# A graph-attention and mixture-of-experts kernel: a new order in its front, bias rows in bf16 parts, and an overflow step taken into the loop

### What is the reference?

```python
def _L0_gnn_ref(x, ...):                      # x: layer-normalised rows
    h = (x @ W.T).reshape(n, 8, 64)
    e = leaky_relu(sum(h[src] * a_src) + sum(h[dst] * a_dst), 0.2)
    e = e * (1.0 + et_emb[edge_type]) * edge_weight[:, None]
    alpha = softmax of e over the edges of each target node (max at least 0)
    out = zeros.at[dst].add(h[src] * alpha) + x
    return layernorm(out) * ln_gamma + ln_beta
def _L0_ffn_ref(x, ...):                      # x: layer-normalised rows
    w, idx = top_k(sigmoid(x @ Wg.T + bg), 2);  cw = w / w.sum(), per expert
    nx = layernorm(x)
    h1 = (nx * gamma[e] + beta[e]) @ W1[e] + b1[e]      # 512 -> 256, e = 0..63
    h3 = (nx * gamma[e] + beta[e]) @ W3[e] + b3[e]
    y = sum over the token's two experts of cw * (silu(h1) * h3) @ W2[e] + cw @ b2
    z = (silu(nxs @ Ws1 + bs1) * (nxs @ Ws3 + bs3)) @ Ws2 + bs2,  nxs = nx * gs + bs
    return y + z
x = x + _L0_gnn_ref(layernorm(x), ...);  x = x + _L0_ffn_ref(layernorm(x), ...)
```

### What was edited?

- ACT loads W first, then x, then the attention vectors as eight contiguous rows of 128; TensorE turns these into eight columns in PSUM (`pe_attn`), from which VectorE fills `ablk`. TensorE waits for all six small loads ahead of that.
- The casts of the edge rows and their turn on TensorE move behind the statistics of x and behind V.
- ACT copies `dext` and makes the first one-hot key piece ahead of the table copies; VectorE makes key piece 0 before, and the tile words and counts behind, the run boundaries. The products for the group starts (`segment_ends`) and what VectorE does with them (`segments`) move behind group 0 of the selection, the packing behind group 1, and one register load goes behind each of the groups 2 to 16.
- `b1` and `b3` are loaded three times into 96 partitions (six loads behind the shared weights), and split by VectorE into three bf16 parts (`bias_high`, `bias_low`, around the last two `best_two`). In `up` the float32 bias product becomes one of bf16, over 96 rows. 
- The overflow counts are taken in pairs 2 to 4 instead of before the pairs. The first overflow step becomes a 33rd step of the loop (NJ = 33), run always, with 64 slots; its expert is read from a register, SP loads its weights behind those of the last pair. The loop at the end runs over the steps that are left: none on this input.

```diff
+            act.dma_start(W_sb[:, :, :], W.rearrange("(t p) d -> p t d", p=P)).then_inc(s("w_in"), 16)
...
-            act.dma_start(attn[:, 0, :], a_src.rearrange("h d -> (h d)").rearrange("(t p) -> p t", p=P)).then_inc(s("small_in"), 16)
-            act.dma_start(attn[:, 1, :], a_dst.rearrange("h d -> (h d)").rearrange("(t p) -> p t", p=P)).then_inc(s("small_in"), 16)
+            for side, a in enumerate((a_src, a_dst)):
+                act.dma_start(attn[side * A:side * A + A, :], a.rearrange("h d -> (h d)").rearrange("(t p) -> t p", p=P)
+                              ).then_inc(s("small_in"), 16)
...
+            pe.wait_ge(s("small_in"), 96)
+            T(ps[:, 2, 0:2 * A], attn[:, :], 2 * A).then_inc(s("pe_attn"), 1)
...
-            words = [v.value_load(wword_i[0:1, n:n + 1], min_val=0, max_val=1 << 24) for n in range(NWORD)]
...
+            def load_word(n):
+                words.append(v.value_load(wword_i[0:1, n:n + 1], min_val=0, max_val=1 << 24))
...
+                if g == 0:
+                    segments()
+                if g == 1:
+                    pack_words()
+                if 2 <= g < NWORD + 2:
+                    load_word(g - 2)
...
+            def bias_high():
+                v.wait_ge(s("sh_in"), 16 * 9)
+                link(v.tensor_copy(bt[:, :, :], bst[:, :, :]))
+                link(v.tensor_tensor(bst[:, :, :], bst[:, :, :], bt[:, :, :], ALU.subtract))
+
+            def bias_low():
+                v.tensor_copy(bt[EH:2 * EH, :, :], bst[EH:2 * EH, :, :])
+                link(v.tensor_copy(bmid[low_rows, :, :], bst[low_rows, :, :]))
+                link(v.tensor_tensor(bst[low_rows, :, :], bst[low_rows, :, :], bmid[low_rows, :, :], ALU.subtract))
+                v.wait_ge(s("cmat"), 3)
+                link(v.tensor_scalar(cmat[:, :, :], cmat[:, :, :], above[:, 0:1], None, ALU.subtract))
+                link(v.tensor_copy(bt[low_rows, :, :], bst[low_rows, :, :]))
...
-                pe.matmul(ps[:, 2 + k, :], sel[:, k, :], bb1[:, :], start=True, stop=False, skip_group_check=True)
+                for n, (row, half) in enumerate(biases):
+                    pe.matmul(ps[:, 2 + k, :], sel[0:3 * EH, row, :], bt[:, half, :], start=(n == 0), stop=False, skip_group_check=True)
...
-            sp.wait_ge(s("pe_y"), NPAIR - 1)
...
+            sp.wait_ge(s("pe_up"), NPAIR - WB + 1)
+            e = load_over(slice(0, 1), NPAIR % WB, w13_landed[NPAIR % WB])
+            sp.wait_ge(s("pe_y"), NPAIR - WB + 1)
+            load_over_down(e, NPAIR % WB, w2_landed[NPAIR % WB])
+            sp.wait_ge(s("pe_y"), NJ - 1)
...
-            for j in range(NPAIR + 1):
-                if j < NPAIR:
+            for j in range(NJ + 1):
+                if j < NJ:
...
-                    up(j % 2, j % WB, 2, "pe_up")
-                    if j + 1 < NPAIR:
+                    up(j % 2, j % WB, rows_of(j) // TS, "pe_up", [(j % 2, 2 * j // EH)] if j < NPAIR else [(0, 0), (1, 1)])
+                    if j + 1 < NJ:
```

More of the change, by code:

```diff
@@ L626, in hot_dst @@
                 act.activation(k, k, ACT.Relu, bias=ones[:, 0:1], scale=-1.0).then_inc(s("hot_dst"), 1)
+            act.wait_ge(s("dx_in"), 48)
+            act.copy(dext[:, :], dext_i[:, :]).then_inc(s("dx_f"), 1)
             act.wait_ge(s("emb_done"), 1)
             hot_dst(0)
+            for n in range(NSH):
+                act.wait_ge(s("pe_tab"), n + 1)
+                c0, c1 = 512 * n, min(512 * n + 512, NPAD)
+                act.copy(tabT[:, c0:c1], ps[0:2 * H, (3, 6, 7)[n], 0:c1 - c0]).then_inc(s("act_tabT"), 1)
             hot_dst(1)
@@ L804, in _ @@
             o.then_inc(s("pe_v"), 1)
+            pe.wait_ge(s("erow_f"), 1)
+            for k in range(4):
+                b, col = 4 + k // 2, (k % 2) * NC
+                T(ps[:, b, col:col + P], erowf[:, 0, k, :])
+                o = T(ps[:, b, col + P:col + NC], erowf[0:NC - P, 1, k, :], NC - P)
+            o.then_inc(s("pe_erow"), 1)
             def turn_x(t):
@@ L1250, in sum_sides, with pack_words @@
                 summed.append(chain[0])
+            def pack_words():
+                by_word = witem[:, :].rearrange("p (n j) -> p j n", j=WPW)
+                link(v.tensor_copy(wword[:, :], by_word[:, WPW - 1, :]))
+                for j in range(WPW - 2, -1, -1):
+                    link(v.scalar_tensor_tensor(out=wword[:, :], in0=wword[:, :], scalar=16.0, in1=by_word[:, j, :], op0=ALU.mult,
+                                                op1=ALU.add))
+                link(v.tensor_copy(wword_i[:, :], wword[:, :]))
+            def load_word(n):
+                words.append(v.value_load(wword_i[0:1, n:n + 1], min_val=0, max_val=1 << 24))
+            words = []
             picked, summed = [], []
@@ L1591, in _ @@
             shared_add(2, SPARE[1])
-            for j in range(NPAIR):
+            for j in range(NJ):
                 v.wait_ge(s("pe_up"), j + 1)
```

308 lines of the change are left out of this document (169 added, 139 removed).

### What does the profiler show before the change?

One profiled execution on the slowest core, in us unless ns is written; L12 is line 12 of the kernel. 1 busy time (PEld: TensorE's weight loads), 2 busy tenths in 40 slices (PEclk: granted clock), 3 DMA queues, 4 the chain that ended last, 5 costly groups with the idle time before them and its releaser, 6 DMA issues.

```text
span 793.9 us, 9487 instructions
## 1 busy us (share of the span) xinstructions
PE 632.9 (80%) x3122; PEld 305.2 (38%) x3122; DVE 486.7 (61%) x936; ACT 230.8 (29%) x555; POOL 277.3 (35%) x290
## 2 busy tenths in 40 slices
PE   2849998523899999988089999999999989898630
PEld 1626666512333333333076554333333333333210
DVE  1947778877899999988985864333343322322206
ACT  0362554501755554434365121100110101101100
POOL 1000003776577777778530021212223232232110
PEclk9978998755899999999558999999999999999975
DMA  7403646965679987795521028989999999999328
GB/s 235 122 1 102 160 160 200 270 182 147 192 210 319 322 262 208 213 362 155 229 93 40 1 85 297 386 319 359 410 405 414 412 411 411 412 412 357 112 69 320
DMA packets 69137, 194.02 MB, mean 244 GB/s; under 512 B 15495, under 2 KB 16625, under 8 KB 69090
## 3 DMA queue, kind: packets, MB, share of 16 engines
q1 hardware_dynamic: 37172, 99.80, 34.3%
q0 software_dynamic: 19440, 56.41, 22.7%
q10 hardware_dynamic: 12478, 37.23, 12.2%
HBM read 184.04 MB, written 16.58 MB: 253 GB/s over the span
## 4 chain that ended last, share of the span: by engine, by line
PE 55%; DMA 16%; DVE 16%; issue 6%; POOL 3%; ACTq 2%; DVEq 1%; ACT 1%; SPq 0%; POOLq 0%
PE ps L918 16%; PE ps L1023 11%; DMA arena<-in_L_ffn_W_dram 5%; DMA edge<-in_L_ffn_W_dram 5%; PE ps L1036 5%; PE ps L854 5%; PE ps L782 4%; PE ps L873 4%; PE ps L1019 3%; PE ps L963 2%; PE ps L957 2%; DMA ring<-y_rows 2%; DMA arena<-edge_keys 1%; POOL ring L512 1%; PE ps L1071 1%
## 5 line engine op out<-in xcount | busy, mean ns | idle before, releaser
L1580 DVE TENSOR_TENSOR nxb<-ps,nxb 128x256 f32<-128x256 f32 (+1 forms) x33 | 14.0, 425 | 160.5 <-ACT nxb L738 99.2
L545 POOL DMA_INDIRECT y_rows<-nxb,slot_tab x32 | 33.4, 1043 | 201.6 <-ACT nxb L741 201.6
L512 POOL DMA_INDIRECT nxb<-h_rows,srcx x50 | 48.1, 962 | 148.6 <-DMA h_rows<-ring 124.9
L512 POOL DMA_INDIRECT ring<-h_rows,srcx x74 | 72.9, 986 | 23.6 <-issue 20.4
L1023 PE MATMUL ps<-arena,nxb 128*64 128x512 f32 x352 | 80.4, 598 | 0.0
L918 PE MATMUL ps<-ring,edge 128*128 128x512 f32 x148 | 67.3, 603 | 7.1 <-issue 6.4
L782 PE MATMUL ps<-ident,nxb 128*128 128x128 f32 (+1 forms) x248 | 50.3, 322 | 26.1 <-ACT nxb L685 23.1
L782 PEld LDWEIGHTS ps<-ident,nxb 128*128 128x128 f32 (+1 forms) x248 | 38.8, 206 | 74.8 <-issue 69.3
L738 ACT ACTIVATE nxb<-ps 128x256 f32<-128x256 f32 (+1 forms) x33 | 12.7, 383 | 178.6 <-PE ps L1023 178.6
L1036 PE MATMUL ps<-arena,nxb 128*64 128x512 f32 x260 | 63.9, 604 | 0.9 <-DVE nxb L1583 0.9
L1340 DVE TENSOR_TENSOR xn<-ps,xn 128x512 f32 x88 | 60.9, 692 | 3.2 <-PE ps L918 2.9
(11 more groups left out here) (292 smaller groups left out, 1109.0 us busy)
## 6 DMA issues: line engine op xcount, KB each, us to landing
arena<-in_L_ffn_W_dram SPq DMA_DIRECT2D x47, 1024.0 KB, 10.6
arena<-in_L_ffn_W_dram ACTq DMA_DIRECT2D x29, 1024.0 KB, 10.1
edge<-in_L_ffn_W_dram SPq DMA_DIRECT2D x20, 1024.0 KB, 9.5
arena<-edge_keys SPq DMA_DIRECT2D x22, 320.0 KB
ring<-y_rows SPq DMA_DIRECT2D x9, 512.0 KB, 5.7
ring<-edge_keys SPq DMA_DIRECT2D x10, 320.0 KB
h_rows<-ring SPq DMA_DIRECT2D x10, 256.0 KB, 2.0
nx_rows<-nxb SPq DMA_DIRECT2D x10, 256.0 KB, 2.0
```

Of the source, the lines that this page charges most:

```text
L512: pool.indirect_dma_start(out=slot(k), out_offset=None, in_=h_d[:, :], in_offset=bass.IndirectOffsetOnAxis(ap=srcx[:, k:k + 1], axis=0)).t ...
L545: pool.indirect_dma_start(out=y_d[:, :], out_offset=bass.IndirectOffsetOnAxis(ap=at, axis=0), in_=yo[:, u, :], in_offset=None, bounds_chec ...
```

### How long did it take before?

| | |
|---|---|
| three executions, median (lowest to highest) | 797.16 us (796.65 to 797.21) |
| the profiled execution: its own time, its span | 795.74 us, 793.9 us |
| mean granted TensorE clock | 0.904 |
| busy, share of the span: PE, DVE, ACT, POOL | 80%, 61%, 29%, 35% |
| chain that ended last, by engine | PE 55%, DMA 16%, DVE 16%, issue 6% |
| DMA | 194.02 MB, 244 GB/s on average |

### What was expected?

It took VectorE's list to bound the front, TensorE the early pairs, weight loading the late ones. Terms 6.2 - 0.3 - 0.3 + 5.9 + 11.5 = 23.0 off 795.74, plus 1.42 for the median, gave 774 us, range 766 to 782.

### Did it help?

Faster: a run takes 2.5% less time than it did.

The changed kernel takes 777.39 us (median of four, 776.11 to 777.69) against 797.18 before: ratio 0.9754, interval 0.9735 to 0.9774, that is 19.8 us less. Run again on another occasion it took 775.57, ratio 0.9741 (0.9705 to 0.9777). The forecast was 774 with a range from 766 to 782. The profiled execution took 777.69 us with a span of 775.9, 18.0 less than the span before.

The account below looks back on a forecast made before the run.

Parts of the forecast that it names:

- Front: Up to the first tile of h: selection starts 8.15 us earlier, 1.9 given back; 6.2 us gained, between 3 and 9.
- rival (4): Front: small loads not earlier, statistics of x wait until 19.36; 2.4 us more, 776; counted within the forecast's 72 in 100.
- Register loads: Selection: 1.27 us of loads per two groups, covered by VectorE's 1.59 us wait; 0.3 us lost in all (0 to 1.5).
- Routing: Routing: 8.7 us of bias parts on VectorE, mostly hidden in its idle time; net 0.3 us lost.
- Bias product: Pairs: bf16 product saves 0.74 us a pair, counting in about eight TensorE-bound pairs; 5.9 us gained (4.5 to 7.0).
- Rival (2): Pairs: the weights bind from the first pair, so the bias saving is hidden everywhere; 780 us; chance 8 in 100.
- Overflow step: After the last pair's `up` begins: 20.7 us to the reading of y instead of 32.48; 11.5 us gained (10 to 13).
- Rival (5): Late pairs: longer waits lower TensorE's clock, 1.4 us a pair lost; 794 or about 800 us; chance 6 in 100.

Follow-up runs that it names:

- bias product four times: Changed kernel with the bf16 bias product of each of the 32 pairs made four times; 782.88 us, ratio 0.9823 to the kernel before.
- overflow step behind the loop: Changed kernel with the overflow step taken out of the loop, all its steps behind the pairs, weights asked for there; 789.16 us, ratio 0.9906 to the kernel before.

### Why was the prediction right, and where it was not?

- **Front, 6.2 forecast, 3.2 found: the step that failed.** "... the small loads land at some time between 14.52, when the last is now issued, and 19.36, when VectorE now goes on: I take the middle, 17.0." They landed at 19.97. The step took the landing to follow the issue; the runs show that it follows what was asked for earlier: 19.97 behind 3.6 MB, 6.15 ahead of them. So rival (4), the statistics waiting as long as now, is what happened, at 3.0 us instead of its 2.4. The rest of the front was right: from the landing to the first turn of x 14.42 us passed (14.0 forecast), from there to the selection 21.95 (22.2 forecast), with the register loads gone, and from the selection to the first tile of h 6.05 (4.23 + 1.9 = 6.1 forecast).
- **Register loads: the number right, the mechanism not.** The period of two groups is unchanged at 6.3; the 1.0 lost is the first tile of h, 4.68 instead of 3.70, at the lower clock (0.76 from 62 to 67). But the forecast had 1.27 us of loads fill a wait of 1.59 and named as its sign that the wait shrinks to about 0.3. It stayed at 1.59: the loads run beside the sum ahead of them, so the cover was not thin.
- **Routing: right.** 91.07 against 91.01, with 5.5 us more of VectorE's work in it.
- **Bias product, 5.9 forecast, 3.7 found: mis-sized, with a wrong end.** Per pair it was 0.64 (periods of 8.27 before and 7.63 now), not 0.74: from its start to the next row the new product takes 0.33, and 0.96 - 0.33 is 0.63; the 0.22 that was taken off is a product's share in a row of equal ones. Eight pairs gave 5.2. TensorE bound more than eight: the earlier trace rows has it busy for 74.00 of 74.00 us from 546 to 620, and before, the pairs went on at its 8.27 until then, although the DMA engines were full; how both could be is not shown. Up to the fifteenth pair 9.0 were gained in the changed kernel, and the waits of the later ones took 5.3 back. A bound fits these two kernels: what counts over the whole stretch is how much of the DMA engines' idle share in the early pairs is put to use, 0.18 of 78.06 us is 14.1, 0.13 of 72.88 is 9.5, so 4.6 at most, against 3.7 found. It does not fit the bias product four times, which gives 4.6 back by the same sum and cost 5.9 to 7.5. Rival (2) was half right: the weights bind, but not from the first pair.
- **Overflow step: right.** 20.7 us forecast from the last pair on; 20.40 or 20.41 in six profiles. In the changed kernel's own one it was 22.12, as the last pair's products ran partly at the lower clock, 1.7 us more.
- **Rival (5), the clock: its sign came, its price did not.** The prediction counts itself wrong if the clock in the pairs falls, and it fell, to 0.95 and 0.89. It cost the 1.7 us of the last pair and no more that was found. Two of its figures were off: the late pairs before had waits of up to 2.03 us (at 721.08) at a clock of 1.00, not 0.94, and the 2.9 us lost behind 752.21 are 2.8 by its own rows.
- **Sum.** 23.0 was forecast, 18.0 found between the profiled executions, of which 1.9 (softmax and items) were in no term and come from the clock in the sum over edges, as the last section shows; the medians lie 19.8 apart. That the measured time lies in the range owes something to luck: the terms themselves gave 16.1. The centre missed by 3.4.

### What carries over to other kernels?

A transfer's landing time is read from what was asked for before it, not from when it is issued: a few hundred bytes that everybody waits for belong ahead of the megabytes. Where two resources take turns as the bound, a saving on one was here worth no more than what the other still had idle over the whole stretch, not the saving times the rounds in which the first one binds. Register loads in a row are a plain cost on their engine; one behind a longer instruction that it need not wait for runs beside it.

### What did the runs show of the hardware?

- Behind the idle time of the layer norms (21.7 to 22.5 us on TensorE) the granted clock stays at 0.50 for some 24 us of nearly unbroken work in some profiles and some 32 in others, and then rises; the code there is the same. Two profiles, over 30 us from 23.0 us behind the first statistics of the layer norms, which is about 1 us ahead of the end of that wait, and over the 10 us that follow: first the changed kernel again, then the overflow step behind the loop:

```profile
394.91:424.91 30.00, 27.62 (x127) 24.73 (x128) 24.89 (x83) 22.54 (x34) 5.42 (x8) 0.58 0.24 88
424.91:434.91 10.00, 9.91 (x28) 4.56 (x27) 7.51 (x20) 0.69 (x1) 0.00 (x0) 1.00 0.00 0
```

```profile
397.28:427.28 30.00, 27.39 (x121) 25.55 (x122) 23.23 (x77) 22.34 (x34) 5.50 (x9) 0.50 0.24 88
427.28:437.28 10.00, 10.00 (x26) 4.56 (x24) 6.49 (x24) 0.90 (x2) 0.00 (x0) 0.87 0.00 0
```

  The clock over the 30 us is 0.58 in one and 0.50 in the other, and from the first statistics of the layer norms to the first pair it took 91.4 and 94.7 us. All fourteen profiled executions, also the one in which that wait was filled, are of these two kinds: ten with 0.58 to 0.60 and 91.0 to 91.6 us, four with 0.50 and 94.7 to 94.9 us. What decides between them is not shown. A step of some 3.5 us in one profile says nothing on a change.
- The sum over edges shows the same in small: from its first product to the layer norms it took 173.9 to 174.5 us with a clock of 0.79 to 0.84 in its first 10 us, or 175.0 to 176.0 with 0.69 to 0.76. The kernel before was of the longer kind in its profile (175.95), the changed kernel of the shorter (174.09): these are the 1.9 us in no term of the forecast.
